# Two-layer attention and FFN megakernel: score pairs moved amid the down products and to the head of each half round, one value projection in another bank

## The diff under test

- LEAD goes from 28 to 36 tiles, so WIDE_FROM from 36 to 28: eight more score tiles come before the rounds. `down` can be issued in two parts, and a score pair stands behind its first 12 matmuls and another behind its last 12.
- In a round the score pair of the first half stands ahead of the turned tiles of that half (not in the very first round), that of the second half behind its turned tiles as before.
- The second half of the value projection, ("v1", 1), goes to the bank of the outputs, and VectorE adds its bias (`values1(1)`) after the 16th maximum and not between the second and third `low_part`. The first product with V waits for it; score tile 3 now waits for `xnT_ready` in its place.
- The second bank of the turned rows ("xt", 1) of the next batch is another one.
- On VectorE the FFN rows, the gates, `max_low` and two of the `outputs1` stand at other maxima.

```diff
@@ -40,14 +40,14 @@
 NPAIR = NH // 2
-LEAD = 4 * GH + 12
+LEAD = 4 * GH + 20
 WIDE_FROM = 4 * NH - LEAD
 DEAL_GELU = 2
-FFN_ROWS, GATES = (19, 21, 23, 25), (24, 26, 29, 33)
+FFN_ROWS, GATES = (21, 25, 29, 33), (23, 27, 31, 35)
 RSQRT = 13
@@ -88,7 +88,7 @@
-PLACED = {"xt": (2, 0), "xh": (3, 0), "qk": (1, 2, 3, 4), "v1": (5, 0), "dup": (2, 2, 2, 2, 3, 4, 2, 3), "down": (4, 1, 2, 3), "mt": (2, 2, 3, 2)}
+PLACED = {"xt": (2, 5), "xh": (3, 0), "qk": (1, 2, 3, 4), "v1": (5, 7), "dup": (2, 2, 2, 2, 3, 4, 2, 3), "down": (4, 1, 2, 3), "mt": (2, 2, 3, 2)}
@@ -280,7 +280,7 @@
         bank_of, before = misc_banks(order)
-        misc_bank = m_bank + t_bank + s_bank
+        misc_bank = m_bank + t_bank + s_bank + [o_bank]
         s_ring = s_bank + m_bank[0:1]
@@ -1137,7 +1137,7 @@
                     elif m == 3:
-                        pe.wait_ge(v1_ready.sem, v1_ready.at(b, 2))
+                        pe.wait_ge(xnT_ready.sem, xnT_ready.at(b, 2 * DC))
                     elif m == 2:
@@ -1170,7 +1170,7 @@
                     if g:
-                        pe.wait_ge(p1_ready.sem, p1_ready.at(b, (3, 19, 33)[g - 1]))
+                        pe.wait_ge(p1_ready.sem, p1_ready.at(b, (3, 19, WIDE_FROM - 3)[g - 1]))
                     misc_done(nc.tensor.transpose(misc(b, ("mt", g))[0:4 * GH, 0:P], nm1[:, g % 2, :],
@@ -1211,6 +1211,8 @@
                         pe.wait_ge(o_step.sem, o_step.at(b, 3 * (NKV + g - 1) + 1))
+                    if (g, k) == (0, 0):
+                        pe.wait_ge(v1_ready.sem, v1_ready.at(b, 2))
                     for h in range(GH):
@@ -1218,19 +1220,21 @@
-                def down(t):
+                def down(t, first, last):
                     name = ("down", t)
-                    misc_take(pe, b, name)
-                    if t == 1:
+                    if first == 0:
+                        misc_take(pe, b, name)
+                    if first == 0 and t == 1:
                         pe.wait_ge(mx1_done.sem, mx1_done.at(b, FIRST))
-                    for n in range(3 * HC):
+                    for n in range(first, last):
                         i, part = n // 3, n % 3
                                               w1T[:, part, i, :], start=(n == 0), stop=(n == 3 * HC - 1))
-                    misc_done(mm, name)
+                    if last == 3 * HC:
+                        misc_done(mm, name)
@@ -1247,8 +1251,10 @@
                 for t in range(TT):
-                    down(t)
-                    scores_ahead(FIRST + 4 + 2 * t)
+                    down(t, 0, 12)
+                    scores_ahead(FIRST + 4 + 4 * t)
+                    down(t, 12, 3 * HC)
+                    scores_ahead(FIRST + 6 + 4 * t)
@@ -1256,8 +1262,11 @@
                             n = 4 * GH * g + GH * k + 2 * hp
+                            first = hp == 0 and n > 0
+                            if first and n + LEAD < 4 * NH:
+                                scores_ahead(n + LEAD)
                             scores_turned(g, k, hp)
-                            if n + LEAD < 4 * NH:
+                            if not first and n + LEAD < 4 * NH:
                                 scores_ahead(n + LEAD)
@@ -1568,11 +1577,8 @@
                 dve.wait_ge(qf_ready.sem, qf_ready.at(b, 1))
-                low_part(0)
-                low_part(1)
-                values1(1)
-                low_part(2)
-                low_part(3)
+                for j in range(4):
+                    low_part(j)
@@ -1602,15 +1608,18 @@
                         negate_max(g)
-                    if i == 15 and g >= 2:
-                        outputs1(b, g - 2)
-                    if m == FIRST + 5 or i == 2 and g >= 2:
+                    if m == FIRST - 1:
+                        values1(1)
+                    if m == 4 * NH - 9:
+                        outputs1(b, 0)
+                    if m == FIRST + 5 or i == 10 and g >= 2:
                         max_low(g - 1)
                         gate_of(b, 1, t, e16[:, t, 0:DIM])
+                outputs1(b, 1)
                 max_low(NG - 1)
                     first_norm(b + 1)
```

## What the kernel has to compute

```python
xn = _layernorm(x)                                # layer 1 of 0 and 1
q, k, v = xn @ Wq + bq, xn @ Wk + bk, xn @ Wv + bv   # (4, 512, 256), 16 heads of 16 channels
attn = softmax(q @ k.T / sqrt(16))                # 512 x 512 scores for each head, no mask
out = (attn @ v).transpose(0, 3, 2, 1).reshape(4, 512, 256)
s = out @ Wo + bo
D = gelu(xn.astype(float16) @ W0.T + bias0).astype(float16)   # 256 -> 1024
E = (D @ W1.T + bias1).astype(float16)                        # 1024 -> 256: the "down" product
x = x + s * silu(E)
```

## The kernel as it stood

| what | value |
|---|---|
| device time, median of 3 runs | 861.7 us (861.08 to 867.68) |
| the profiled execution: device time, span | 866.01 us, 864.2 us |
| granted TensorE clock, mean | 0.966 of full speed |
| PE (matmul) busy | 793.5 us, 92% |
| DVE (VectorE) busy | 622.0 us, 72% |
| ACT (ScalarE) busy | 467.0 us, 54% |
| POOL (GpSimd) busy | 305.5 us, 35% |
| chain that ended last | PE 67%, DVE 16%, issue 9%, ACT 5% |
| row maxima, line 1581 | 256 x 683 ns = 161.0 us on DVE |
| exponentials, line 866 | 256 x 600 ns = 133.4 us on ACT |

### Profiler output for the unedited kernel

The page is one execution under the profiler, slowest core; times in us unless marked ns, Lnnn a source line. Parts: engine busy times, 40 slices in busy tenths (PEclk is TensorE's granted clock), DMA queues, the critical chain, the costliest instruction groups (busy, mean ns, idle before and its releaser), DMA issues.

```text
span 864.2 us, 13269 instructions
## 1 busy us (share of the span) xinstructions
PE 793.5 (92%) x4608; PEld 487.2 (56%) x4608; DVE 622.0 (72%) x1655; ACT 467.0 (54%) x946; POOL 305.5 (35%) x260
## 2 busy tenths in 40 slices
PE   4877766989999999999999999999999999999996
PEld 2544445765435667775435667775435667775433
DVE  6869687685886667776886667776886667776762
ACT  4784635153576776233576776233576776233563
POOL 0847553030201888100201888100201888100201
PEclk9998787899999999999999999999999999999998
DMA  8230000218201311017301311017201310017200
GB/s 266 74 87 20 25 0 26 79 74 232 63 3 31 82 55 33 1 67 214 63 3 31 81 56 31 1 70 227 47 3 31 82 31 1 2 69 227 48 3 25
DMA packets 56818, 55.37 MB, mean 64 GB/s; under 512 B 14256, under 2 KB 43312, under 8 KB 56752
## 3 DMA queue, kind: packets, MB, share of 16 engines
q1 hardware_dynamic: 52768, 49.63, 20.3%
q10 hardware_dynamic: 3664, 3.84, 1.6%
q0 software_dynamic: 320, 1.05, 0.4%
HBM read 39.00 MB, written 15.24 MB: 63 GB/s over the span
## 4 chain that ended last, share of the span: by engine, by line
PE 67%; DVE 16%; issue 9%; ACT 5%; POOL 2%; DMA 1%; SPq 0%; POOLq 0%; DVEq 0%; ACTq 0%
PE bank L916 14%; PE bank L1027 6%; PE bank L1013 5%; PE bank L951 5%; PE bank L1216 5%; PE bank L1129 5%; PE bank L1231 5%; DVE mx L1581 4%; PE bank L994 3%; PE bank L1157 3%; PE bank L1201 3%; PE bank L962 2%; PE bank L1149 2%; ACT region L757 2%; PE bank L1206 2%
## 5 line engine op out<-in xcount | busy, mean ns | idle before, releaser
L1581 DVE TENSOR_REDUCE mx<-bank 128x1 f32<-128x512 f32 x256 | 161.0, 683 | 27.4 <-PE bank L1157 24.0
L598 POOL TENSOR_TENSOR region<-region 128x512 f32<-128x512 f32 x80 | 105.8, 1322 | 172.9 <-DVE region L1401 168.2
L916 PE MATMUL bank<-xnT,wrope 128*128 128x512 f32 x320 | 150.4, 614 | 9.4 <-ACT region L740 7.8
L866 ACT ACTIVATE region<-bank 128x512 f32<-128x512 f32 x256 | 133.4, 600 | 43.5 <-PE bank L1206 42.4
L757 ACT ACTIVATE region<-region,nb 128x128 f32<-128x128 f32 x256 | 81.5, 390 | 90.9 <-DVE nb L1408 90.8
L916 PEld LDWEIGHTS bank<-xnT,wrope 128*128 128x128 f32 x320 | 59.8, 198 | 73.3 <-issue 68.7
L594 POOL TENSOR_TENSOR region<-region,sin_sb 128x512 f32<-128x512 f32 x60 | 82.1, 1368 | 31.7 <-ACT region L740 31.1
L627 POOL TENSOR_TENSOR region<-region,bo_bc 128x256 f32<-128x256 f32 x16 | 11.7, 729 | 217.3 <-DVE region L1457 217.3
L951 PE MATMUL bank<-region 128*128 128x128 f32 x512 | 76.5, 296 | 2.8 <-ACT region L752 1.4
L1394 DVE TENSOR_TENSOR region<-bank,cos_sb 128x512 f32<-128x512 f32 x80 | 54.4, 685 | 34.0 <-PE bank L916 33.7
L738 ACT ACTIVATE region<-bank 64x512 f32<-64x512 f32 x80 | 47.5, 594 | 51.9 <-DVE region L1394 37.7
(11 more groups left out here) (142 smaller groups left out, 1363.0 us busy)
## 6 DMA issues: line engine op xcount, KB each, us to landing
wrope<-in_wrope SPq DMA_DIRECT2D x80, 128.0 KB, 2.2
scratch<-region SPq DMA_DIRECT2D x16, 512.0 KB, 4.9
Qp<-scratch SPq DMA_DIRECT2D x56, 128.0 KB, 3.5
Kp<-scratch SPq DMA_DIRECT2D x56, 128.0 KB, 3.7
scratch<-region SPq DMA_DIRECT2D x16, 256.0 KB, 6.0
X<-in_x SPq DMA_DIRECT2D x4, 512.0 KB, 4.0
out<-X SPq DMA_DIRECT2D x16, 128.0 KB, 2.0
VW<-v_rows SPq DMA_DIRECT2D x16, 102.0 KB, 2.8
```

Source lines behind the costliest of these rows:

```text
L598: nc.gpsimd.tensor_tensor(dst, dst, tiles(sw[:, r % 2, :], i), ALU.add)\
L866: nc.scalar.activation(P1[:, n % 8, :], turned_bank(n)[:, :], ACT.Exp, scale=SCALE1)\
L916: mm = nc.tensor.matmul(misc(b, name)[:, 0:width], lhs(c), xnT[:, c, :], start=(c == 0), stop=(c == DC - 1))
L1581: nc.vector.tensor_reduce(mx1[:, g % 2, column:column + 1], scores_bank(m)[:, :], AX.X, ALU.max)\
```

## Measured

New time over old: 0.9889, so faster.

The changed kernel takes 856.58 us (851.76 to 857.22), beside 864.63 us for the kernel before. The ratio over all runs is 0.9889, 95% interval 0.9841 to 0.9937 (the two medians alone give 0.9907).

What follows compares the result with a forecast made beforehand. Layer 1 of each batch was taken as paced by waits between in-order TensorE and VectorE. +1.8 - 5.7 - 0.5 = -4.4 us a batch, -17.6 in four, gave 844 us, range 834 to 856.

Steps and rivals of the forecast that it cites:

- A second pair adds 0.3 to 0.5 us to a down product: Down products of layer 1: a second score pair lengthens each by 0.3 to 0.5 us, about +1.8 us a batch.
- The value bias leaves VectorE's path: Stage of the sixteen first maxima: the bias, 0.69 us, no longer stands ahead of them on VectorE, -0.5 us a batch.
- Nine wide rounds at the pace of the exponentials: Rounds without scores: nine at 2.16 us each, set by the exponentials, take 19.4 us a batch.
- Seven score rounds take 20.3 us: Rounds with scores: seven take 20.3 us; with nine wide ones 39.7 in place of 45.4, -5.7 us a batch.
- The steady round: One score round: with the first pair at the head it falls from 3.14 us to TensorE's own work, about 2.6.
- strongest rival: Score rounds: head pair stalls TensorE when VectorE lags, starving ScalarE; at 3.8 us a round, kernel 869 us; slower given 0.04.
- VectorE's own work is the limit of the rounds: Score rounds: negations, a turned output and low parts add some 2.3 us on VectorE, now the limit.

## Looking back

### Why the forecast had the direction right and twice the size

The main cause of the measured outcome: a steady score round fell from 3.14 to 2.68 us, because the pair at its head lets VectorE take maxima while the turned tiles run, and there are seven score rounds a batch in place of nine. The score rounds of the four batches lost 32.8 us in all; the two extra wide rounds a batch (16.9) and the longer down products (8.6) gave 25.5 back, the value bias took off 3.0, and the stretch ahead of the first batch's layer 1 cost 1.0: 9.3 us between the two profiles.

Undone one at a time: without the head pairs the kernel took 859.49 us beside 866.62 for the kernel before, and the score rounds 22.7 in place of the 21.6 of undisturbed batches (those in which the granted clock stayed at 1.00); without the larger lead it took 857.26, and the undisturbed sum of down, score and wide stages is 56.2 us in place of 56.7. So the larger lead adds nothing to the head pairs. Alone it gains 1.1 us a batch, the head pairs alone 2.6, and together 2.2 (58.84 to 56.66), because both take away the same idle time of VectorE: it idles 3.5 us in the undisturbed score rounds before, 2.2 with the larger lead alone, 1.0 with the head pairs alone and 1.0 with both.

- **A second pair adds 0.3 to 0.5 us to a down product, 1.8 a batch.** Under-sized: 0.53 each (14.66 us for four products in place of 12.52), 2.1 a batch, 1.4 us too little in four.
- **The value bias leaves VectorE's path, 0.5 us a batch.** Right mechanism, under-sized: 1.0 us in three batches, and none in the first, whose up stage stayed at 20.4 us. Together 3.0 in place of 2.0. Alone on the kernel before, it shortened the same stage in the same three batches.
- **Nine wide rounds at the pace of the exponentials.** Right: 2.1 us each, 4.2 a batch for two.
- **Seven score rounds take 20.3 us. This is the step that failed.** The steady round was right (2.6 forecast, 2.68 measured). The sum took VectorE's extra work into account, but not where it falls: VectorE leaves the down products about one pair and a gate behind (30 maxima fall into the rounds, not the 28 of seven rounds), and at the start of the second round the pair at the head had to wait for maxima that it had not done, with the turned tiles locked behind it. Undisturbed rounds took 21.6: 20.6 of work on VectorE and 1.0 in which it idled. In two of four batches the granted clock fell to 0.50 within two microseconds of that wait, and they took 22.7 and 23.1. With that one pair put behind its turned tiles VectorE idled 0.3 us, the rounds took 20.9 in every batch, and the kernel 848.77 us beside 866.62, a ratio of 0.9795. That this is the 0.98 forecast is in part luck, since the rounds, the products and the bias each missed their terms. The prediction had named this stall as its strongest rival, but priced it for all rounds or none; it hit one.
- **VectorE's own work is the limit of the rounds.** Right, and harder than said: it is busy 20.6 us in the seven rounds, above the 20.3 forecast for them, so that figure could not be reached with this work in them. At 20.9 us it is busy 98% of them. The Trainium skill, "VectorE: DVE Perf Modes", section "The perf-mode tier table", says that a reduction has only the basic rate whatever its operands are; no run here tried another operand. Back to back a maximum of 128 x 512 took 2.48 / 4 = 0.62 us in every kernel; the 683 ns of the table ahead of the change is the duration of one, and neighbours overlap, so that 256 of them keep VectorE busy 161.0 us and not 175.

Together: 17.6 us were forecast and 9.3 measured between the profiles. Of the 8.3 us between them the score rounds are 7.2 (32.8 in place of four times 10.0), the down products 1.4 and the stretch ahead of layer 1 1.0; the value bias gave back 1.0 and the wide rounds 0.3.

Not settled: whether the pair's wait brings the fall of the clock. With the larger lead, falls in the score rounds came in two of four batches with the pair at the head of the second round and in none of eight without it. With the small lead they came in three of four with it, but also in four of twelve without it, where TensorE waits for VectorE as well. And with the same wait, two batches of the changed kernel had no fall. So of what the moved pair saved, the 0.7 us of an undisturbed batch are shown to be the stall's; the rest of the 1.8 and 2.2 us in the two disturbed batches is not. The Trainium skill, "TensorE: Matmul & The Clock Gate", section "A second HAM failure mode: psum-queue depth-cycling", tells of a matmul stream that goes through PSUM banks, idles briefly between groups and so loses its clock again and again. The traces do not decide whether that is at work here: in batch 1 TensorE, busy for 0.87 us of the microsecond before and with three waits of 0.4 us, was at 0.50 two microseconds later, but after the same waits in batch 2 it stayed at 1.00.

### What to carry to other kernels

An in-order engine that feeds two others should issue first for the one that is the limit, but only once that one has caught up: where a stage hands over a backlog, a matmul that waits for it at the head locks out the engine that could have worked. Two edits that remove the same idle time do not add up, so price the second with the first in place. And compare the new sum for a stage with the busy time that its busiest engine needs there, what the stage before leaves over included: a forecast below it is wrong before any run.

### What the hardware showed beyond that

The clock's falls come and go between batches with the same instructions: the score rounds of the changed kernel took 21.59 and 21.58 us at a clock of 1.00 and 22.68 and 23.12 with a fall to 0.50; with the small lead one batch took 30.01 us where 27.50 is the undisturbed time. Other stages repeat far more closely: the down products take 12.52 to 12.53 or 14.66 to 14.67 us in all four batches of all seven kernels, and the stretch from the last product with V to the next batch's first scores 118.18 to 118.20 us. A cause of these falls is not shown.
